# Route and expert stages of a decoder layer: another order of loads and of the last two groups, expert rows asked for in the route stage, outputs scattered in halves

### What does this kernel compute?

```python
x = x + _L0_xattn_ref(...)                    # ends with y @ Wp + bp
x = x + _L0_ffn_ref(_layernorm(x), ...)

# _L0_ffn_ref, shortened
logits = jnp.einsum('bsh,eh->bse', x, router_w) + router_b
weights_flat = jax.nn.softmax(logits, axis=-1).reshape(n_tok, n_exp)      # 4096 x 8
topk_vals, topk_idx = jax.lax.top_k(weights_flat, 2)
# expert 7 is a pass-through; each of experts 0..6 takes its first 512 tokens
h = jax.nn.relu(jnp.einsum('ceh,ehi->cei', inputs, experts_inter))        # 256 -> 1024
out = jnp.einsum('cei,eih->ceh', h, experts_out) * in_w[..., None]        # 1024 -> 256
combined = jnp.zeros_like(x_flat).at[used_idx].add(out.reshape(-1, hidden))
combined = combined + x_flat * (noop_w * noop_mask)[:, None]
```

### What does the change do?

SyncE asks for z3 and z4 before the first expert's weights, for z7 before the store of group 1, and, at the end of the route stage, for the rows of the first two experts. Groups 3 and 4 are no longer interleaved: `back(3)` comes before `front(4)`, on TensorE the logits of group 3 before the output of batch 7, and GpSimd's copy for batch 7 between the two batches of group 3's scatters. In the expert stage `turn` of the next expert stands between the two products, and outputs are counted, scaled and scattered in two halves of 256 rows.

```diff
--- before.py
+++ after.py
@@ -1574,17 +1574,20 @@
 
             for b in range(KZ):
                 load(b)
-            for k in range(WEIGHT_SLOTS):
-                load_weights(sp, g, i, k, k)
             reload(3)
             reload(4)
+            load_weights(sp, g, i, 0, 0)
             reload(5)
             store(0)
             reload(6)
-            store(1)
+            load_weights(sp, g, i, 1, 1)
             reload(7)
-            for n in range(2, NG):
+            for n in range(1, NG):
                 store(n)
+            for n in range(NG - KR, NG):
+                sp.wait_ge(sent[n % KR], batches_of_buffer(n, KR) * 16 * 2 * TT)
+            for k in range(WEIGHT_SLOTS):
+                load_slot_rows(sp, g, k, k)
             sp.wait_ge(stored, B * 16)
 
         @block.scalar
@@ -1746,10 +1749,12 @@
                         dve.wait_ge(sent_ready, n + 1)
 
             front(0)
-            for n in range(NG):
-                if n + 1 < NG:
-                    front(n + 1)
+            for n in range(NG - 2):
+                front(n + 1)
                 back(n)
+            back(NG - 2)
+            front(NG - 1)
+            back(NG - 1)
 
         @block.tensor
         def _(pe):
@@ -1796,14 +1801,21 @@
             turn_z(0)
             for b in GROUPS[0]:
                 output(b)
-            for n in range(NG):
-                if n + 1 < NG:
-                    for b in GROUPS[n + 1]:
-                        output(b)
+            for n in range(NG - 2):
+                for b in GROUPS[n + 1]:
+                    output(b)
                 if n > 0:
                     positions(n - 1)
                 for b in GROUPS[n]:
                     logits(b)
+            for b in GROUPS[NG - 2]:
+                logits(b)
+            positions(NG - 3)
+            for b in GROUPS[NG - 1]:
+                output(b)
+            positions(NG - 2)
+            for b in GROUPS[NG - 1]:
+                logits(b)
             positions(NG - 1)
 
         @block.gpsimd
@@ -1813,24 +1825,35 @@
                     wait_apart(pool, passed, xn_ready, b + 1)
                     nc.gpsimd.tensor_copy(rows[n % KR][:, 1, tiles(b), 0:D], rows[n % KR][:, 0, tiles(b), 0:D]).then_inc(copied, 1)
 
+            def scatter(n, b):
+                for c in range(2):
+                    for t in range(tiles(b).start, tiles(b).stop):
+                        pool.indirect_dma_start(
+                            out=g["slot_rows"], out_offset=bass.IndirectOffsetOnAxis(ap=idx[n % KR][:, c, t:t + 1].bitcast(U32), axis=0),
+                            in_=rows[n % KR][:, c, t, :], in_offset=None, bounds_check=SLOTS - 1, oob_is_err=False).then_inc(sent[n % KR], 16)
+
             twice(0)
             for n in range(NG):
-                if n + 1 < NG:
+                if n + 1 < NG - 1:
                     twice(n + 1)
                 wait_apart(pool, passed, sent_ready, n + 1)
                 wait_apart(pool, passed, copied, GROUPS[n][-1] + 1)
-                for b in GROUPS[n]:
-                    for c in range(2):
-                        for t in range(tiles(b).start, tiles(b).stop):
-                            pool.indirect_dma_start(
-                                out=g["slot_rows"], out_offset=bass.IndirectOffsetOnAxis(ap=idx[n % KR][:, c, t:t + 1].bitcast(U32), axis=0),
-                                in_=rows[n % KR][:, c, t, :], in_offset=None, bounds_check=SLOTS - 1, oob_is_err=False).then_inc(sent[n % KR], 16)
+                scatter(n, GROUPS[n][0])
+                if n + 1 == NG - 1:
+                    twice(n + 1)
+                for b in GROUPS[n][1:]:
+                    scatter(n, b)
             for n in range(NG - KR, NG):
                 pool.wait_ge(sent[n % KR], batches_of_buffer(n, KR) * 16 * 2 * TT)
 def load_weights(sp, g, i, e, k):
 
     sp.dma_start(g["wi"][k][:, :, :], i["wi"][e].rearrange("(c p) f -> p c f", p=P)).then_inc(g["weights_in"][k], 16)
     sp.dma_start(g["wo"][k][:, :, :], i["wo"][e].rearrange("(c p) d -> p c d", p=P)).then_inc(g["weights_in"][k], 16)
+
+
+def load_slot_rows(sp, g, e, k):
+
+    sp.dma_start(g["f_rows"][k][:, :, :], g["slot_rows"][bass.ds(e * CAP, CAP)].rearrange("(t p) c -> p t c", p=P)).then_inc(g["rows_in"][k], 16)
 
 
 def expert_stage(nc, g, i):
@@ -1841,8 +1864,9 @@
         r = Resources(nc, ctx)
         K = WEIGHT_SLOTS
         CTT = CAP // P
+        HALVES = 2
         wi, wo, weights_in = g["wi"], g["wo"], g["weights_in"]
-        rows = [r.sb(f"f_rows_{k}", [P, CTT, ROW], F32) for k in range(K)]
+        rows, rows_in = g["f_rows"], g["rows_in"]
         y = [r.sb(f"f_y_{k}", [P, CTT, D], F32) for k in range(K)]
         wih, wil = (r.sb(f"f_{n}", [P, DC, FI], F32R) for n in ("wih", "wil"))
         woh, wol = (r.sb(f"f_{n}", [P, FC, D], F32R) for n in ("woh", "wol"))
@@ -1851,7 +1875,6 @@
         pT = r.ps("f_pT", [P, DC, CAP])
         pH = r.ps("f_pH", [P, 4, CAP])
         pO = r.ps("f_pO", [P, CTT, D])
-        rows_in = [r.sem(f"f_rows_in_{k}") for k in range(K)]
         wi_high, wi_low, wo_high, wo_low, x_high, x_low, h_high, h_low = (r.sem(f"f_{n}") for n in (
             "wi_high", "wi_low", "wo_high", "wo_low", "x_high", "x_low", "h_high", "h_low"))
         tr_done, h_done, o_done, y_ready, added = (r.sem(n) for n in ("f_tr_done", "f_h_done", "f_o_done", "f_y_ready", "f_added"))
@@ -1870,17 +1893,12 @@
 
         @block.sync
         def _(sp):
-            def load_rows(e, k):
-                sp.dma_start(rows[k][:, :, :], g["slot_rows"][bass.ds(e * CAP, CAP)].rearrange("(t p) c -> p t c", p=P)).then_inc(rows_in[k], 16)
-
             def body(e, k):
                 wait_apart(sp, passed, wo_low, e - K + 1)
                 load_weights(sp, g, i, e, k)
                 wait_apart(sp, passed, added, (e - K + 1) * 16 * CTT)
-                load_rows(e, k)
-
-            for k in range(K):
-                load_rows(k, k)
+                load_slot_rows(sp, g, e, k)
+
             with sp.Fori(1, NX // K) as m:
                 for k in range(K):
                     body(m * K + k, k)
@@ -1910,17 +1928,18 @@
                         last = three_passes(nc, pH[:, f % 4, :], (wih[:, d, cols], wil[:, d, cols]), (xh[:, d, :], xl[:, d, :]),
                                             d == 0, d == DC - 1)
                     last.then_inc(h_done, 1)
+                if follow:
+                    turn(e + 1, 1 - k)
                 pe.wait_ge(wo_low, e + 1)
                 pe.wait_ge(h_low, e * FC + FC)
-                at_least(pe, y_ready, e)
+                at_least(pe, y_ready, e * HALVES)
                 for t in range(CTT):
-                    if t == CTT - 1 and follow:
-                        turn(e + 1, 1 - k)
                     for f in range(FC):
                         toks = slice(t * P, (t + 1) * P)
                         last = three_passes(nc, pO[:, t, :], (hh[:, f, toks], hl[:, f, toks]), (woh[:, f, :], wol[:, f, :]),
                                             f == 0, f == FC - 1)
-                last.then_inc(o_done, 1)
+                    if t % HALVES == HALVES - 1:
+                        last.then_inc(o_done, 1)
 
             experts(pe, body)
 
@@ -1942,11 +1961,11 @@
             def body(e, k, follow):
                 for f in range(FC):
                     if f == SPLIT_WO:
-                        at_least(act, o_done, e)
+                        at_least(act, o_done, e * HALVES)
                         nc.scalar.activation(woh[:, :, :], wo[k][:, :, :], ACT.Copy).then_inc(wo_high, 1)
                     act.wait_ge(h_done, e * FC + f + 1)
                     if f == 0:
-                        at_least(act, o_done, e)
+                        at_least(act, o_done, e * HALVES)
                     nc.scalar.activation(hh[:, f, :], pH[:, f % 4, :], ACT.Relu).then_inc(h_high, 1)
                 if follow:
                     split_wi(e + 1, 1 - k)
@@ -1979,26 +1998,27 @@
                 if follow:
                     split_wi(e + 1, 1 - k)
                     split_x(e + 1)
-                dve.wait_ge(o_done, e + 1)
                 at_least(dve, added, (e - K + 1) * 16 * CTT)
-                for t in range(CTT):
-                    last = nc.vector.tensor_scalar(y[k][:, t, :], pO[:, t, :], rows[k][:, t, D:D + 1], None, ALU.mult)
-                last.then_inc(y_ready, 1)
+                for half in range(HALVES):
+                    dve.wait_ge(o_done, e * HALVES + half + 1)
+                    for t in range(half * CTT // HALVES, (half + 1) * CTT // HALVES):
+                        last = nc.vector.tensor_scalar(y[k][:, t, :], pO[:, t, :], rows[k][:, t, D:D + 1], None, ALU.mult)
+                    last.then_inc(y_ready, 1)
 
             experts(dve, body)
 
         @block.gpsimd
         def _(pool):
             def body(e, k, follow):
-                pool.wait_ge(y_ready, e + 1)
                 at_least(pool, added, e * 16 * CTT)
```

(17 more changed lines are left out.)

### Where does the old version spend its time?

The page is one execution under the profiler, slowest core; times in us unless marked ns, Lnnn a source line. Parts: engine busy times, 40 slices in busy tenths (PEclk is TensorE's granted clock), DMA queues, the critical chain, the costliest instruction groups (busy, mean ns, idle before and its releaser), DMA issues. The chain is left out here.

```text
span 2996.9 us, 47889 instructions
## 1 busy us (share of the span) xinstructions
PE 2690.3 (90%) x17026; PEld 1552.5 (52%) x17026; DVE 2097.7 (70%) x5553; ACT 1581.1 (53%) x2120; POOL 684.7 (23%) x731
## 2 busy tenths in 40 slices
PE   6879999997888986999999999999999999765597
PEld 5646666664666653444444444444444444354487
DVE  5658888886355356888888888888888888267353
ACT  3424444443222220777777877877777777610232
POOL 1027777777000001000000000000000000016222
PEclk9979999999999995999999999999999999875799
DMA  7864444443698977433433443443343342042243
GB/s 236 314 209 133 134 135 133 133 134 97 230 305 293 323 266 175 96 78 70 98 81 72 93 88 75 84 98 73 76 98 80 71 96 52 23 128 69 53 127 64
DMA packets 276291, 389.15 MB, mean 130 GB/s; under 512 B 50285, under 2 KB 166347, under 8 KB 271856
## 3 DMA queue, kind: packets, MB, share of 16 engines
q1 hardware_dynamic: 258224, 358.04, 44.4%
q0 software_dynamic: 8640, 11.58, 1.8%
q10 hardware_dynamic: 9216, 16.78, 1.5%
HBM read 225.33 MB, written 164.86 MB: 130 GB/s over the span
## 5 line engine op out<-in xcount | busy, mean ns | idle before, releaser
L1372 ACT ACTIVATE d_prob<-d_pS 128x1024 f32<-128x1024 f32 (+4 forms) x1088 | 1001.7, 955 | 358.4 <-PE d_pS L1451 179.9
L1304 DVE TENSOR_REDUCE d_part<-d_pM 128x1 f32<-128x512 f32 x1040 | 674.3, 686 | 73.6 <-PE d_pM L1422 55.1
L1469 PE MATMUL d_pY<-d_prob,d_v 128*32 128x512 f32 (+4 forms) x4352 | 541.2, 569 | 0.6 <-ACT d_prob L1372 0.6
L1422 PE MATMUL d_pM<-d_kc,d_qc 48*128 48x512 f32 x1288 | 527.3, 466 | 7.8 <-DMA d_kc<-c1h 4.9
L1451 PE MATMUL d_pS<-d_qc,d_kc 49*128 49x512 f32 (+1 forms) x1664 | 484.3, 446 | 14.2 <-ACT d_prob L1372 14.2
L1422 PEld LDWEIGHTS d_pM<-d_kc,d_qc 48*128 48x128 f32 x1288 | 229.6, 189 | 231.5 <-DVE d_part L1304 116.8
L708 ACT ACTIVATE b_prob<-b_pS 128x1024 f32<-128x1024 f32 (+3 forms) x256 | 180.1, 705 | 309.7 <-PE b_pS L761 307.7
L675 DVE RECIPROCAL b_rec<-b_pY 128x128 f32<-128x128 f32 x256 | 242.9, 952 | 75.8 <-PE b_pY L780 75.8
L1284 DVE CUSTOM_DVE_ANT_0 d_larger<-d_pM,d_future 128x384 f32<-128x384 f32 (+3 forms) x512 | 227.9, 488 | 82.4 <-PE d_pM L1410 40.7
L1451 PEld LDWEIGHTS d_pS<-d_qc,d_kc 49*128 49x128 f32 (+1 forms) x1664 | 223.2, 181 | 68.4 <-ACT d_prob L1372 57.2
L655 DVE CUSTOM_DVE_ANT_0 b_masked<-b_pM,b_future 128x128 f32<-128x128 f32 (+3 forms) x512 | 223.0, 460 | 29.0 <-PE b_pM L742 21.9
(11 more groups left out here) (255 smaller groups left out, 4545.9 us busy)
## 6 DMA issues: line engine op xcount, KB each, us to landing
b_q<-q0h SPq DMA_DIRECT2D x128, 256.0 KB, 4.2
d_v<-v SPq DMA_DIRECT2D x32, 1024.0 KB
d_kc<-c1h SPq DMA_DIRECT2D x128, 200.2 KB, 6.9
v<-c_vx SPq DMA_DIRECT2D x32, 768.0 KB
q0h<-a_qh SPq DMA_DIRECT2D x16, 1024.0 KB, 4.5
q0l<-a_ql SPq DMA_DIRECT2D x16, 1024.0 KB, 7.4
b_q<-q0l SPq DMA_DIRECT2D x64, 256.0 KB, 4.1
z<-b_z ACTq DMA_DIRECT2D x64, 256.0 KB, 2.0
```

What stands on the lines that cost most here:

```text
L1304: nc.vector.tensor_reduce(part[k][:, c, n:n + 1], pM[:, slot, :], AX.X, ALU.max, negate=True).then_inc(job_read, 1)
L1372: nc.scalar.activation(prob[0:n, prob_slot(it, c), 2 * j:2 * j + 2, lo:S], pS[0:n, j, :, lo:S], ACT.Exp, scale=HW ** -0.5).then_inc(exp_do ...
L1422: nc.tensor.matmul(pM[:, slot, :], qc[k][half(a, PARTS), j, t * P:(t + 1) * P], kc[k][half(a, PARTS), j, n * S:(n + 1) * S], start=True, s ...
L1469: last = nc.tensor.matmul(pY[32 * h:32 * h + 32, lo:S], v[k][0:n, c, 32 * h:32 * h + 32], prob[0:n, prob_slot(it, c), h, lo:S], start=j == ...
```

### What were the times without the change?

| | us |
|---|---|
| median of 3 runs (range) | 3006.58 (3004.12 to 3011.78) |
| the profiled execution, its time | 2998.63 |
| the profiled execution, its span | 2996.9 |
| granted TensorE clock, mean share of full speed | 0.948 |
| busy: PE / DVE / ACT / POOL | 2690.3 / 2097.7 / 1581.1 / 684.7 |

### What happened to the run time?

New time over old: 0.9868, so faster.

| | before | with the change |
|---|---|---|
| median, us (range) | 3005.58 (3004.12 to 3011.78), 4 runs | 2967.33 (2960.64 to 2972.92), 4 runs |
| ratio of times | | 0.9868, 95% interval 0.9846 to 0.989 |
| span of the profiled execution, us | 2996.9 | 2958.9 |
| granted TensorE clock, mean | 0.948 | 0.951 |

The account below looks back on a forecast made before the run. Two waits for z tiles were taken to set the route stage's pace. Terms 22 + 1.5 + 3 + 4.6 = 31 us, a little held back, took 3006.6 to 2977 us, range 2967 to 2991.

Parts of the forecast that it names:

- VectorE's wait of 13.6 us for the work on z7 goes: Route stage: VectorE's 13.58 us wait before the positions of group 1 goes, as z7 is asked for about 30 us earlier.
- VectorE's wait of 7.4 us for the work on z3 goes: Route stage: VectorE's 7.41 us wait before batch 2 goes, as z3 is asked for ahead of all weights.
- GpSimd then works the last groups off without a wait, 2 us: Route stage: scatters queue on GpSimd 1.28 us apart; the 2.24 us wait ahead of the last group's scatters goes.
- Asking for the first experts' rows before the barrier: 1.5 us: Start of expert stage: hides part of the rows' 3.69 us until the weight split limits; about 1.5 us.
- The expert loop: 0.5 us an expert, 3 in all: Expert stage: eight transposes (0.87 us) move into TensorE's 1.46 us gap before the outputs; 0.5 us an expert, 3 in all.
- The last expert ends with two scatters in place of four, and half the scalings: 4.6 us: End of expert stage: two scatters, 1.86 us apart, in place of four, and half the multiplication; 4.6 us.
- Something held back for new waits: Whole kernel: a little of the 31 us sum held back for new waits, giving 2977 us.
- The strongest way to a slower kernel: z7 late as before, expert rows landing at 16.8 us, transposes held some 4 us in five experts: about 3014 us; slower 0.02.

### Why the time fell, and where the prediction missed

The change gave 38 us (3005.58 to 2967.33 us, ratio 0.9868, interval 0.9846 to 0.989); 29.6 were forecast, as 3006.6 to 2977 us. The main cause is the order of SyncE's queue in the route stage. With the loads reordered and nothing else, the kernel took 2987.43 us against 3009.06 for the kernel before, and the route stage, from its first memset to the start of the last scatter, took 155.9 us in place of 175.7: 19.8 us less, of 22.4 us less with the whole change. The tiles z3 and z7 had been asked for late, and TensorE's waits for them passed to VectorE and from there to GpSimd's scatters. The steps of the prediction, one by one:

- *VectorE's wait of 13.6 us for the work on z7 goes.* Right. With only the store of group 1 put back ahead of that load, VectorE waited 13.9 us again and the stage grew by 12.6 us. Standing behind 2 MB of weights did little harm to z7: TensorE waited 3.0 us for it, while VectorE had other work.
- *VectorE's wait of 7.4 us for the work on z3 goes.* Right: no idle time is left ahead of that instruction, in the changed kernel, with the loads reordered alone, and with z7 asked for behind the store again. The Trainium skill, "DMA: Bandwidth & Descriptors", section "Queues, rings and completion order", says that each DMA engine takes the descriptors of a ring in ring order. The traces agree, as the wait was 7.41 us with 4 MB of weights ahead of the load of z3 and none without. No run put z3 alone back.
- *GpSimd then works the last groups off without a wait, 2 us.* Right in size; measured 2.7 us, the difference of the route stage with and without the new group order. It was the wait ahead of group 3, not of the last group.
- *Asking for the first experts' rows before the barrier: 1.5 us.* Measured 2.2 us: the stretch from the last scatter to the first matmul of the experts was 15.8 us without it and 13.6 us in every kernel that had it. As forecast, the split of the weights behind the barrier now sets it.
- *The expert loop: 0.5 us an expert, 3 in all.* This is the step that failed, by size: the stretch gave 6.1 us. The mechanism was right, the transposes move into a gap that TensorE has anyway. The time at which the rows land was forecast well too: they were to be asked for 8.4 us into an expert and to be there at 12.1, and they were asked for 7.7 to 8.2 us after its first product began, and the transposes started at 11.5 to 12.0. What was wrong is the price of that lateness. Of the 0.87 us of transposes the prediction counted only 0.5 as gained. In the trace the four waits for rows are 1.7 us together and mostly inside the gap, so nearly all of the 0.87 us is gained: an expert takes 24.4 us where it took 25.3, no more than the last expert (24.4 us), which has no transposes in it, and 25.2 with the transposes put back. That is 4.9 us over the stage. The other 1.2 us belongs to no part of the change: the first product of the stage begins at 1.2 GHz, with matmuls 0.43 us apart; before the change 12 of them passed until they came 0.23 us apart, after it 6, and each matmul at the lower clock costs 0.2 us. In the four other kernels it was 12, 8, 6 and 13, and the ones with 6 and 13 have the code of the changed kernel up to there. This part of the miss is luck.
- *The last expert ends with two scatters in place of four, and half the scalings: 4.6 us.* Right, 4.3 us.
- *Something held back for new waits.* The sum of 31 us was cut to 29.6, against 35.1 us in the four stretches. No new wait was found that cost that much.

The difference of 8.4 us between 29.6 and 38 is thus 3.1 us in the experts, 1.4 held back, 0.8 in the other stretches together, and some 3 that lie ahead of the route stage (2.9 in the two profiled executions), in stages that the change does not touch. The prediction had no term for those, and no change caused them as far as the traces show: the route stage starts anywhere from 2610.7 to 2622.3 us in six traces. The range reached down to 2967 us from a start of 3006.6; the measured ratio 0.9868 of that start is 2966.9 us. So about half of the miss, these 3 us and the 1.2 of the clock, is scatter between executions, and the range left no room for it and the mis-sized terms together.

The strongest way to a slower kernel, rows landing too late for the early transposes, was real and had been priced too low. With outputs scattered whole and the transposes early, the kernel took 3010.32 us: 36 us more in the experts than with the halves (208.3 against 172.5), some 7 us on each of five experts where the prediction had put 4, because TensorE waited 6 us for the rows and its clock fell to half meanwhile. The halves look like a 4 us trim of the end, and they are what makes the early transposes pay.

### What carries over to other kernels?

A queue that serves several consumers in program order should be read for what stands ahead of each load: a store that waits for late data, or megabytes that nobody needs yet. In this kernel that order alone was worth 20 of the 22 us of the route stage. When a chain crosses engines, take the wait on the last engine (here VectorE's 13.6 us), not the longest one upstream (TensorE's 17.3 us), as its worth. And where work is moved earlier, compare the landing of its inputs with the new place in microseconds: here the same move of the transposes gained 5 us in the expert stage where TensorE waited at most 0.7 us for the rows, and cost 30 us (208.3 against 178.7 us before) where they were asked for some 6 us later in each expert.

### What did the runs show of the hardware?

In the kernel before, the third of the four accumulating scatters of an expert took 2.4 to 2.6 us in six of seven experts, the others 1.5 to 1.6. The timeline of the kernel before, VectorE and GpSimd, expert stage:

```profile
2838.36 2.29 DVE L1975 TENSOR_TENSOR f_wol<-wo,f_woh 128x2048 fp32r<-128x2048 f32 x1 [1.11 <-ACT f_woh L1946]
...
2863.65 2.29 DVE L1975 TENSOR_TENSOR f_wol<-wo,f_woh 128x2048 fp32r<-128x2048 f32 x1 [1.11 <-ACT f_woh L1946]
```

```profile
2839.56 2.52 POOL L1997 DMA_INDIRECT out<-f_y,f_rows  x1 [0.30 <-issue]
...
2864.72 2.64 POOL L1997 DMA_INDIRECT out<-f_y,f_rows  x1 [0.30 <-issue]
```

The subtraction ends at 2840.65 and 2865.94 us, and the scatter that began beside it ends 1.43 and 1.42 us later; so it looks as if the scatter could not go on until VectorE was done. In the last expert no subtraction runs beside the scatters, and the third took 1.55 us. In the changed kernel the two no longer meet, and the longest of its 28 scatters took 1.60 us; with the transposes put back they met again, and the scatters beside the subtraction took 2.5 to 2.7 us. The Trainium skill, "SBUF — State Buffer", section "SBUF: two separate sides", tells of GpSimd being locked out of the ports that it shares with VectorE, and so unable to write the descriptors of its DMAs, while VectorE runs an operation that takes both, such as a float32 copy within SBUF. The rows fit this, with a subtraction in place of the copy; no run took the subtraction away.

Issuing itself can hold SyncE up: the four 128 KB loads of z7, queued right behind 2 MB of weights, took 9.39 us to issue, against 3.82 us where only a store of 1 MB stood right ahead of them.

At the head of the expert stage TensorE ran 6 to 13 matmuls of 512 columns at 1.2 GHz before it ran at 2.4, in six executions. At 0.2 us for each, this moves the stage by up to 1.4 us, between the two extremes in code that is the same up to there.
